# One program for both stages: the first products take their rows before the spectra are complete

### What is the reference?

```python
h = relu(bn1(conv1x1(x)))                  # 256 -> 256, per node
h = bn2(conv1d(h, conv2_w, taps=17, pad=8))  # along the nodes
x_conv = relu(h + x)
x_nmp = (exp(-dist(x @ w_se.T + b_se)) * adj) @ relu(x @ w_msg.T + b_msg)
x = layernorm(x + gru([x_conv, x_nmp], x))   # three gates, 256 each
x = layernorm(x + adj @ (x @ weight) + bias)
```

### Which lines change?

Both stages become one block. The first stage's functions are called by the second's engine programs at their beginning, and its banks are those that the second stage allocates. The rows of frequencies 0 and 1 are split for the first seven pairs (112 of 128 columns) as soon as these are in `spectra`, and those of the last pair straight from its two banks (four pieces of 128x32 on ScalarE, four on VectorE). The last pair's copies to `spectra` come after that. The small loads of the second stage wait for the last transform and the last low taps. Some tiles of the first stage change places in memory so that `hf` lies where the first stage no longer needs anything. Lines that are only indented anew are left out.

```diff
-    rows_and_taps(nc, *FIRST_STAGE["tensors"], sources["w_se"], sources["bse"], ready["s_nodes"])
...
+        rows = rows_and_taps(nc, ctx, ((work[3], gate_banks[1], gate_banks[0]), (work[2], work[4]), (gate_banks[2], work[0], work[1])),
+                             *FIRST_STAGE["tensors"], sources["w_se"], sources["bse"], ready["s_nodes"])
...
+    def spectrum(act, q, k):
+        act.wait_ge(s_f, KT * q + k + 1)
+        act.activation(spectra[:, k, :, bass.ts(q, 2 * NODE_WINDOWS)].rearrange("p r (b w) -> p b r w", b=2),
+                       sums(k), ACT.Copy).then_inc(s_s, 1)
...
+            if q + 1 < PAIRS:
                 for k in range(KT):
-                    act.wait_ge(s_f, KT * q + k + 1)
-                    act.activation(spectra[...], f_banks[k][...], ACT.Copy).then_inc(s_s, 1)
+                    spectrum(act, q, k)
...
+        EARLY = 2 * NODE_WINDOWS * (PAIRS - 1)
+        def first_rows(part, f):
+            return hf[f][part][:, :, :, 0:EARLY], spectra[:, :, 2 * f:2 * f + 2, 0:EARLY]
+        def last_pair(part, k):
+            return hf_both[part][:, k, :, EARLY:P].rearrange("p r (b w) -> p b r w", b=2), rows.sums(k)[:, :, 0:4, :]
...
+            rows.sync(sp)
+            sp.wait_ge(rows.s_f, KT * PAIRS)
+            sp.wait_ge(rows.s_tl, OGROUPS)
             for name in small:
...
-            high_rows(0)
-            high_rows(1)
+            rows.scalar(act)
+            act.wait_ge(rows.s_s, KT * (PAIRS - 1))
+            for f in range(2):
+                to, of = first_rows(0, f)
+                act.activation(to, of, ACT.Copy).then_inc(s_hh_first, 1)
+            for k in range(KT):
+                act.wait_ge(rows.s_f, KT * (PAIRS - 1) + k + 1)
+                for b in range(2):
+                    to, of = last_pair(0, k)
+                    act.activation(to[:, b], of[:, b], ACT.Copy).then_inc(s_hh_first, 1)
+            for k in range(KT):
+                act.wait_ge(s_hl_first, 2 + 2 * (k + 1))
+                rows.spectrum(act, PAIRS - 1, k)
+            act.wait_ge(rows.s_s, KT * PAIRS)
...
-            low_rows(dve, 0, s_hl_first)
-            low_rows(dve, 1, s_hl_first)
+            rows.vector(dve)
+            for f in range(2):
+                dve.wait_ge(s_hh_first, f + 1)
+                (to, of), (high, _) = first_rows(1, f), first_rows(0, f)
+                dve.tensor_tensor(to, of, high.bitcast(F32), ALU.subtract).then_inc(s_hl_first, 1)
+            for k in range(KT):
+                dve.wait_ge(s_hh_first, 2 + 2 * (k + 1))
+                (to, of), (high, _) = last_pair(1, k), last_pair(0, k)
+                for b in range(2):
+                    dve.tensor_tensor(to[:, b], of[:, b], high[:, b].bitcast(F32), ALU.subtract).then_inc(s_hl_first, 1)
...
             def multiply(f):
-                pe.wait_ge(s_hh, f + 1)
+                if f == 0:
+                    pe.wait_ge(rows.s_th, OGROUPS)
+                    pe.wait_ge(s_hh_first, 6)
+                wait(pe, s_hh, f - 1)
...
-                            pe.wait_ge(s_hl_first if f < 2 else s_hl, f + 1 if f < 2 else f - 1)
+                            if f == 0:
+                                pe.wait_ge(s_hl_first, 6)
+                            wait(pe, s_hl, f - 1)
...
+            rows.tensor(pe)
             for f in range(FREQS):
                 multiply(f)
```

More of the change, by code:

```diff
@@ L1 @@
+from collections import namedtuple
 from contextlib import ExitStack
@@ L83 @@
     END = 229344
+    HF = WORK + 22016
     KEPT = END - 256
@@ L148 @@
 FIRST_STAGE = {}
+RowsStage = namedtuple("RowsStage", "sync gpsimd scalar vector tensor spectrum sums s_f s_s s_tm s_th s_tl")
 def transform_rows_and_taps(nc, *tensors):
     FIRST_STAGE["tensors"] = tensors
[L156 to L230, removed]
[L232 to L430 removed]
@@ new lines, in rows_and_taps, with sb, sem, groups @@
+def rows_and_taps(nc, ctx, banks, xT, conv1_wT, bn1, identity, row_dft, taps, tap_dft, weights, spectra, w_seT, se_bias, s_nodes):
+    lower = Memory(nc, [(Memory.WORK, Memory.HF)])
+    upper = Memory(nc, [(Memory.HF, Memory.KEPT)])
+    def sb(name, shape, dt=F32, memory=upper):
+        return memory("tr_" + name, shape, dt)
+    def sem(name):
+        return ctx.enter_context(nc.semaphore("tr_" + name))
+    w_raw = sb("conv1_raw", [P, KT, W_OUT])
+    w = [sb(f"conv1_{part}", [P, KT, W_OUT], F32R) for part in ("high", "low")]
+    x = [sb(f"x_{i}", [P, KT, 2 * P]) for i in range(2)]
+    xp = [[sb(f"x_{part}_{i}", [P, KT, 2 * P], F32R) for part in ("high", "low")] for i in range(2)]
+    se_raw = sb("se_bias", [P, SE_COLS])
+    bn = sb("bn1", [P, 6, KT])
+    ident = sb("identity", [P, P])
+    diag = sb("diagonals", [P, 2 * D])
+    bias = sb("bn1_shift", [P, W_OUT], F32R)
+    all_ones = sb("all_ones", [P, P])
+    tdft = sb("tap_dft", [P, FREQ_ROWS * OPACK])
+    taps_in = [sb(f"taps_{i}", [P, OSTEP, D], memory=lower) for i in range(2)]
+    hp = [[sb(f"h_{part}_{i}", [P, 2, D], F32R, lower) for part in ("high", "low")] for i in range(2)]
+    dft_raw = sb("row_dft_raw", [P, COLS // 2], memory=lower)
+    dft = [sb(f"row_dft_{part}", [P, COLS // 2], F32R, lower) for part in ("high", "low")]
+    ones = sb("ones_rows", [P, P], F32R, lower)
+    c_banks, f_banks, t_banks = banks
+    b_bank = c_banks[2]
+    s_bn_in = sem("bn1_loaded")
+    s_ident = sem("identity_loaded")
+    s_w_in = sem("conv1_loaded")
+    s_se_in = sem("se_bias_loaded")
+    s_dft = sem("row_dft_loaded")
+    s_tdft = sem("tap_dft_loaded")
+    s_x = [sem(f"x_loaded_{i}") for i in range(2)]
+    s_taps_first = sem("first_taps_loaded")
+    s_taps = [sem(f"taps_loaded_{i}") for i in range(2)]
+    s_pool = sem("pool_setup")
+    s_bn = sem("bn_chain")
+    s_diag = sem("diagonals_ready")
+    s_bc = sem("rows_broadcast")
+    s_w = sem("weights_ready")
+    s_xh = sem("x_high")
+    s_xl = sem("x_low")
+    s_c = sem("conv1_done")
+    s_hh = sem("h_high")
+    s_hl = sem("h_low")
+    s_f = sem("spectrum_done")
+    s_s = sem("spectrum_copied")
+    s_tm = sem("taps_transformed")
+    s_th = sem("taps_high")
+    s_tl = sem("taps_low")
+    def groups(q):
+        return range(q * OSTEP, min((q + 1) * OSTEP, OGROUPS))
+    def sums(k):
+        return f_banks[k][:].rearrange("p (b r w) -> p b r w", b=2, r=FREQ_ROWS)
+    def spectrum(act, q, k):
+        act.wait_ge(s_f, KT * q + k + 1)
+        act.activation(spectra[:, k, :, bass.ts(q, 2 * NODE_WINDOWS)].rearrange("p r (b w) -> p b r w", b=2),
+                       sums(k), ACT.Copy).then_inc(s_s, 1)
+    def transformed(g):
+        return t_banks[g % TAP_BANKS][:, 0:KT * FREQ_ROWS * OPACK].rearrange("p (r o) -> p r o", o=OPACK)
+    def weights_of(part, g):
+        return weights[part][:, :, bass.ts(g, OPACK)]
+    def sync(sp):
+        def load_x(q):
+            if q >= 2:
+                sp.wait_ge(s_xl, q - 1)
+            cols = slice((q % 2) * 2 * P, (q % 2 + 1) * 2 * P)
+            sp.dma_start(x[q % 2][:], xT[q // 2][:, :, cols].rearrange("k p c -> p k c")).then_inc(s_x[q % 2], 16)
+        def load_taps(q, first=0):
+            if q >= 2:
+                sp.wait_ge(s_tm, groups(q - 2)[-1] + 1)
+            sp.dma_start(taps_in[q % 2][:, first:len(groups(q))], taps[:, groups(q)[first]:groups(q)[-1] + 1]).then_inc(s_taps[q % 2], 16)
+        sp.dma_start(tdft[:], tap_dft).then_inc(s_tdft, 16)
+        sp.dma_start(taps_in[0][:, 0:OFIRST], taps[:, 0:OFIRST]).then_inc(s_taps_first, 16)
+        sp.dma_start(bn[:, 0:4], bn1).then_inc(s_bn_in, 16)
+        sp.dma_start(ident[:], identity).then_inc(s_ident, 16)
+        sp.dma_start(w_raw[:, :, 0:D], conv1_wT).then_inc(s_w_in, 16)
+        sp.wait_ge(s_pool, 5)
+        sp.dma_start(w_raw[:, :, D:D + SE], w_seT.rearrange("(k p) m -> p k m", p=P)[:, :, 0:SE]).then_inc(s_w_in, 16)
+        for row in (0, 32):
+            sp.dma_start(se_raw[row:row + 1, 0:SE], se_bias[0:SE].rearrange("s o -> o s")).then_inc(s_se_in, 16)
+        load_taps(0, OFIRST)
+        load_x(0)
+        sp.dma_start(dft_raw[:], row_dft).then_inc(s_dft, 16)
+        load_x(1)
+        load_taps(1)
+        for q in range(2, PAIRS):
+            load_x(q)
+            load_taps(q)
+    def gpsimd(pool):
+        pool.memset(all_ones[:], 1.0).then_inc(s_pool, 1)
+        pool.memset(bn[:, 4, :], EPS).then_inc(s_pool, 1)
+        pool.memset(bn[:, 5, :], -0.5).then_inc(s_pool, 1)
+        pool.memset(w_raw[:, :, D:W_OUT], 0.0).then_inc(s_pool, 1)
+        pool.memset(se_raw[:], 0.0).then_inc(s_pool, 1)
+        pool.wait_ge(s_pool, 5)
+        pool.wait_ge(s_bn_in, 16)
+        for n, (to, of, other, op) in enumerate(((3, 3, 4, ALU.add), (3, 3, 5, ALU.pow), (0, 0, 3, ALU.mult),
+                                                 (2, 2, 0, ALU.mult), (1, 1, 2, ALU.subtract))):
+            pool.tensor_tensor(bn[:, to], bn[:, of], bn[:, other], op).then_inc(s_bn, 1)
+            pool.wait_ge(s_bn, n + 1)
+        for q in range(PAIRS):
+            pool.wait_ge(s_xh, q + 1)
```

(175 more changed lines are left out.)

96 lines of the change are left out of this document (removed).

### What did one profiled run look like?

How to read it: one execution, slowest core, us unless ns; L and a number is a source line. 1 busy time by engine, 2 the same in 40 slices (tenths; PEclk the granted TensorE clock), 3 DMA queues, 4 the chain that set the end, 5 groups by cost and what they waited for, 6 DMA issues and landing times.

```text
span 287.8 us, 4030 instructions; the slowest of 8 cores (282.3 to 287.8 us)
## 1 busy us (share of the span) xinstructions
PE 269.5 (94%) x1454; PEld 235.6 (82%) x1454; DVE 194.4 (68%) x412; ACT 147.0 (51%) x257; POOL 74.8 (26%) x94
## 2 busy tenths in 40 slices
PE   7799999989999999999999899999999999999940
PEld 7699999977888888887888688888888888888930
DVE  1965655533446564964854969686999859974994
ACT  3467777763436653545845352647242763224342
POOL 2221111101556427100000027100093100460362
PEclk9999999997988898899989999999989999998985
DMA  5854443004667614254210040220400300002004
GB/s 131 215 156 129 133 133 127 32 0 102 202 199 220 184 73 146 109 183 151 80 67 0 2 146 0 73 75 0 149 2 0 109 2 0 0 32 81 1 0 146
DMA packets 17784, 25.82 MB, mean 90 GB/s; under 512 B 1892, under 2 KB 11748, under 8 KB 17764
## 3 DMA queue, kind: packets, MB, share of 16 engines
q1 hardware_dynamic: 17764, 25.57, 29.7%
HBM read 19.27 MB, written 6.29 MB: 89 GB/s over the span
## 4 chain that ended last, share of the span: by engine, by line
PE 64%; DVE 4%; ACT 3%; DMA 3%; POOL 1%; issue 1%; POOLq 0%; DVEq 0%
PE gl_gate L1311 28%; PE gl_work L1311 14%; PE gl_gate L1342 13%; PE gl_work L1342 4%; DMA gl_spectra_in<-products_f 2%; PE gl_work L1379 1%; DMA products_f<-yf_out 1%; POOL gl_n L769 1%; PE gl_work L1493 1%; PE gl_work L1526 1%; PE gl_work L1392 1%; DVE gl_x L1265 1%; ACT gl_xc L857 0%; DVE gl_nmp_low L1085 0%; DVE gl_yf_low L1098 0%
## 5 line engine op out<-in xcount | busy, mean ns | idle before, releaser
L391 PE MATMUL tr_taps<-tr_tap_dft,tr_taps 128*128 128x224 f32 x148 | 30.3, 357 | 1.3 <-DMA tr_taps<-taps 1.3
L391 PEld LDWEIGHTS tr_taps<-tr_tap_dft,tr_taps 128*128 128x128 f32 x148 | 26.5, 189 | 3.0 <-DMA tr_taps<-taps 1.5
L323 DVE TENSOR_TENSOR taps_spectrum_low<-tr_taps,taps_spectrum_high 128x448 fp32r<-128x448 f32 x37 | 22.8, 624 | 7.3 <-ACT taps_spectrum_high L292 5.7
L292 ACT ACTIVATE taps_spectrum_high<-tr_taps 128x448 fp32r<-128x448 f32 x37 | 21.5, 583 | 12.1 <-PE tr_taps L391 10.8
L788 POOL TENSOR_TENSOR gl_rstd<-gl_moments,gl_eps 128x4 f32<-128x4 f32 (+1 forms) x5 | 2.1, 429 | 93.9 <-DVE gl_moments L1200 93.8
L632 POOL TENSOR_TENSOR hf_low<-spectra,hf_high 128x512 fp32r<-128x512 f32 x14 | 19.2, 1374 | 20.4 <-ACT hf_high L810 20.3
L810 ACT ACTIVATE hf_high<-spectra 128x512 fp32r<-128x512 f32 x16 | 10.0, 629 | 23.3 <-PE gl_gate L1342 23.0
L279 POOL TENSOR_TENSOR tr_x_low<-tr_x,tr_x_high 128x512 fp32r<-128x512 f32 x8 | 10.3, 1294 | 36.0 <-ACT tr_x_high L287 36.0
L1311 PE MATMUL gl_gate<-gl_xc_high,w_ih_high 128*128 128x512 f32 (+1 forms) x46 | 17.8, 387 | 0.9 <-DVE gl_xc_low L1093 0.9
L1311 PE MATMUL gl_gate<-gl_nmp_high,w_ih_high 128*128 128x512 f32 (+1 forms) x46 | 17.9, 390 | 0.0
L1311 PE MATMUL gl_gate<-x_high,w_hh_high 128*128 128x512 f32 (+1 forms) x46 | 17.9, 390 | 0.0
(11 more groups left out here) (286 smaller groups left out, 791.4 us busy)
## 6 DMA issues: line engine op xcount, KB each, us to landing
products_f<-yf_out SPq DMA_DIRECT2D x16, 256.0 KB, 2.4
gl_spectra_in<-products_f SPq DMA_DIRECT2D x8, 512.0 KB, 4.3
tr_taps<-taps SPq DMA_DIRECT2D x6, 640.0 KB, 4.1
tr_x<-xT SPq DMA_DIRECT2D x8, 256.0 KB, 4.4
x<-xT SPq DMA_DIRECT2D x4, 512.0 KB, 4.6
w_ih_raw<-w_ihT SPq DMA_DIRECT2D x4, 384.0 KB, 3.7
out<-gl_res SPq DMA_DIRECT2D x3, 512.0 KB, 3.0
adj<-adjT SPq DMA_DIRECT2D x4, 256.0 KB, 4.3
```

The source lines that it names most:

```text
L292: act.activation(weights_of(0, g), transformed(g), ACT.Copy).then_inc(s_th, 1)
L323: dve.tensor_tensor(weights_of(1, g), transformed(g), weights_of(0, g).bitcast(F32), ALU.subtract).then_inc(s_tl, 1)
L391: mm = nc.tensor.matmul(transformed(g)[:, rows], taps_in[q % 2][:, g - groups(q)[0], k * P:(k + 1) * P], tdft[:], start=True, stop=True)
```

### How fast was the old version?

| what | before |
| --- | --- |
| measured, median of 3 runs | 288.42 us |
| profiled execution, its own time | 289.58 us |
| span of the slowest core in it (core 7) | 287.8 us |
| spans of the 8 cores | 282.3 to 287.8 us |
| mean granted TensorE clock, core 0 and core 7 | 0.990 and 0.941 |
| TensorE busy, core 7 | 269.5 us (94%) |
| VectorE, ScalarE, GpSimd busy | 194.4, 147.0, 74.8 us |
| TensorE's part in the chain that ended last | 64% |
| longest waits of TensorE | 1.7, 1.6 (`hf_high`, L810), 1.3, 1.1 us |

### What was predicted before the run?

TensorE was taken to bound the kernel, standing 1.60 us before the first product; starting that 0.6 to 0.7 us sooner moves everything behind forward, 0.6 us of 288.42. Forecast 287.6 us, range 285.2 to 288.9 us.

### Did it help?

The edit saved 0.7% of the run time.

The changed kernel took 285.29 us (median) where the kernel before took 287.21 us beside it: ratio 0.993, 95% interval 0.9902 to 0.9957, so about 2.0 us less (0.007 of 287.2). That is inside the range of the prediction, but three times the 0.6 us that its sum gave.

What follows compares the result with a forecast made beforehand.

Steps and rivals of the forecast that it cites:

- The path: Between last row transform and first product: the change takes the last pair's copies and the engines' meeting (0.29 us) off it.
- The length: TensorE's 1.60 us standstill at the boundary: first product 0.6 to 0.7 us sooner, about 1.0 us of gap left.
- the last pair's four pieces: ScalarE's copies of the last pair's high rows: 0.19 us for a piece of 32, four at 0.76 us.
- the two wide splits: ScalarE's split of seven pairs for two frequencies: 1.15 us at most from about 62.64 us, ending near 63.8 us.
- The clock: Half clock on cores 4 and 7 behind the gap: sparing them might win 1 to 1.5 us; left out, core 0 unaffected.
- The way to the other side: Pieces cost 0.37 us like wider copies, low rows come late: start at 65.3 us or after, time near 288.8 us.

### Why was the prediction right in its mechanism and wrong in its size?

The prediction said that the change takes the last copies and the engines' meeting out of the path before the first product and moves everything behind it forward, by 0.6 us of 288.4, and that the clock might give 1 to 1.5 us more, which it left out of its sum. (The sum gives 287.8 us; for the 0.2 us from there to the stated 287.6 us it names no term.) The kernel gained 2.0 us (ratio 0.993, 0.9902 to 0.9957; 0.9922 in a second measurement).

The main cause is TensorE's standstill between the last row transform and the first product, and it paid twice: through its length, about 1.2 us, and through the half clock that followed it on some cores, about 0.8 us on the mean core. Two steps of the prediction failed: it added up four short copies end to end that overlap, and it put the clock at nothing.

- **The path was right.** TensorE's wait for the high rows went from 1.60 to 0.47 us on every core, the last copies run beside the products, and the stages behind are as long as before (first to last start of the products 47.8 and 47.9 us on core 0; from there to the end 168.4 and 168.6 us on the mean core).
- **The length was sized at half.** The prediction put the first product 0.6 to 0.7 us sooner, with a gap of about 1.0 us left. It was 1.13 us sooner, with 0.47 us left; counted from the last transform to the first product of frequency 1, the stretch fell from 3.39 to 2.20 us, by 1.19 us. The step that failed was the price of the last pair's four pieces: four times 0.19 us, 0.76 us. The 0.19 us for one piece was right (0.18 to 0.20 us in the trace), but the pieces overlap, and the four together took 0.44 us. The kernel before already showed such an overlap: copies of 0.63 us each, and two of them in 1.15 us. That is 0.32 of the missing 0.5 us. The rest came from the start: the two wide splits took 1.05 us instead of at most 1.15, and the pieces began 0.12 us before the last transform ended, where the prediction had them 0.06 us after it.
- **The clock was set aside for the wrong reason.** Before the change 3 of 8 cores were at half clock for about 3.4 us behind the boundary, and on core 1 that made the products 1.6 us longer than on core 0. The prediction named 1 to 1.5 us for it, but left it out of the sum, since core 0 kept full clock behind the same gap. That the gap alone does not decide it was right; that nothing was therefore to be won was not. The time is that of the slowest of 8 cores, and a loss on 3 of 8 can be on that one. With the old gap kept at 3.39 us, but with the standstill filled with products that nobody reads, the kernel before took 0.9959 of its time (0.9934 to 0.9984) and its clock fell on no core there: 0.8 us less on the mean core, about 1.2 us in the time. In the changed kernel it fell there on none of 16 (two profiles).
- **The two parts add up.** From the mean clock of each core over the runs (two times what is missing to full clock, times the span), the kernel before spent 9.0 us at half clock, most of it in the last stage, the changed kernel 7.5 us: 1.5 us less, worth 0.75 us by estimate. Divided by 3.4 us it is 0.44 such falls for each core, 3 to 4 of 8 cores in an execution, as in the one profile. With 1.19 us that makes 1.9 us; measured were 1.5 and 1.8 us on the mean core and 2.0 and 2.2 us in the time.
- **The single program alone was not it.** With the old order of copies and splits, but no meeting of the engines, the standstill was 1.44 us and the time that of the kernel before (ratio 1.0006, 0.9976 to 1.0036).
- **The way to the other side did not come.** The low rows of the last pair took 0.47 us on VectorE and held TensorE's loads up by 0.18 us, against 0.19 us before.

The Trainium skill, "TensorE: Matmul & The Clock Gate", section "Terms", prices time below full clock as that time by one less the granted share. For 3.4 us at half clock this gives an estimate of 1.7 us; core 1 of the kernel before agrees (1.6 us). In the kernel with the standstill stretched to 1.97 us the seven cores that fell took 1.0 to 2.5 us more over the products than the one that didn't.

What stays open is what makes the clock fall. With the gap of the changed kernel stretched to 1.97 us it fell on 7 of 8 cores and the mean core lost 2.5 us; stretched to 1.73 us (1.25 us on one core) it fell on none, and the mean core lost 1.0 us, the length alone. The kernel before had 1.60 us and the fall on 3 of 8, but there frequency 0's products were held up by the low rows as well (1.78 us to the next frequency; 1.51 us in the stretched kernels at full clock). The length of one standstill doesn't decide it, and each count is of one profile of 8 cores. That the fall goes when the idle time is filled is shown; how much idle time it takes, and why some cores are spared, was not settled.

### What carries over to other kernels?

Price a standstill of TensorE twice: its length, and the clock behind it, read core by core in the stretch that follows. A loss that only some cores have still counts where the slowest core is the time (3 of 8 cores here, about 1.2 us), so one core that was spared is no reason to leave it out. To tell the two prices apart, fill the gap with products that nobody reads: what that wins is the clock, and what is left is the length. And price short copies in a row by the time of a group in the trace, not by the sum of single ones: four of 0.19 us took 0.44 us.
